# Issuing the last quarter's stores from two engines in a four-sweep recurrent convolution

**Profiler page.** How to read it: one execution, slowest core, us unless ns; L and a number is a source line. 1 busy time by engine, 2 the same in 40 slices (tenths; PEclk the granted TensorE clock), 3 DMA queues, 4 the chain that set the end, 5 groups by cost and what they waited for, 6 DMA issues and landing times. The chain is left out here.

```text
span 2936.3 us, 64263 instructions
## 1 busy us (share of the span) xinstructions
PE 2681.1 (91%) x24218; PEld 2456.0 (84%) x24218; DVE 1676.2 (57%) x4892; ACT 702.4 (24%) x1589; POOL 313.9 (11%) x217
## 2 busy tenths in 40 slices
PE   4698766579999999999999979999999999999995
PEld 1272222279999999999999979999999999999995
DVE  8726799934444444666666663444444466666664
ACT  2435555460004555000000006000555400000000
POOL 0000188800000000000012200000000000002220
PEclk9798987789999999999999989999999999999998
DMA  8400099999000000000008969900000000000997
GB/s 357 191 4 1 26 265 285 258 272 96 0 0 0 0 0 0 0 0 0 0 0 93 127 95 273 98 0 0 0 0 0 0 0 0 0 0 6 107 127 102
DMA packets 898709, 204.45 MB, mean 70 GB/s; under 512 B 793568, under 2 KB 892000, under 8 KB 892384
## 3 DMA queue, kind: packets, MB, share of 16 engines
q1 hardware_dynamic: 898656, 203.73, 35.3%
HBM read 136.60 MB, written 67.11 MB: 69 GB/s over the span
## 5 line engine op out<-in xcount | busy, mean ns | idle before, releaser
L1122 PE MATMUL bank<-line,taps 128*128 128x128 f32 x20320 | 2273.5, 274 | 37.0 <-DVE line L1157 35.3
L1122 PEld LDWEIGHTS bank<-line,taps 128*128 128x128 f32 x20320 | 2272.7, 191 | 37.7 <-DVE line L1157 35.6
L1145 DVE SCALAR_TENSOR_TENSOR line<-bank,y 128x128 f32<-128x128 f32 x2032 | 675.5, 332 | 1059.3 <-PE bank L1122 1056.1
L1147 DVE SCALAR_TENSOR_TENSOR y<-bank,y 128x128 f32 (+1 forms) x1520 | 566.1, 372 | 0.0
L1102 ACT ACTIVATE y<-fresh 64x128 f32 (+1 forms) x1024 | 325.6, 318 | 709.6 <-DVE fresh L1147 703.6
L996 POOL TENSOR_TENSOR y<-y,res 128x1024 f32<-128x1024 f32 x48 | 113.7, 2409 | 2155.0 <-DVE y L1147 2050.0
L1091 ACT ACTIVATE y<-y,gn_bias,gn_scale x128 | 93.7, 802 | 614.1 <-DMA y<-x_rows 612.0
L785 PE MATMUL bank<-z,c 128*128 128x512 f32 x256 | 151.1, 746 | 75.7 <-DVE x L924 72.8
L785 PEld LDWEIGHTS bank<-z,c 128*128 128x128 f32 x256 | 58.4, 239 | 167.7 <-DVE x L924 98.0
L1147 DVE SCALAR_TENSOR_TENSOR fresh<-bank,y 128x128 f32<-128x128 f32 x512 | 143.9, 281 | 0.1
L848 POOL TENSOR_TENSOR x<-x,half 128x512 f32<-128x512 f32 x96 | 119.5, 1275 | 2.9 <-DVE x L919 2.9
(11 more groups left out here) (138 smaller groups left out, 565.1 us busy)
## 6 DMA issues: line engine op xcount, KB each, us to landing
xb<-in_x SPq DMA_DIRECT2D x16, 2048.0 KB, 17.4
xc<-in_x SPq DMA_DIRECT2D x32, 1024.0 KB, 10.0
x_rows<-x SPq DMA_DIRECT2D x64, 512.0 KB, 8.7
y<-x_rows SPq DMA_DIRECT2D x32, 1024.0 KB, 11.6
res<-x_rows SPq DMA_DIRECT2D x128, 256.0 KB, 6.3
out<-y SPq DMA_DIRECT2D x48, 512.0 KB, 10.9
out<-y SPq DMA_DIRECT2D x32, 160.0 KB, 3.9
out<-y SPq DMA_DIRECT2D x16, 128.0 KB, 2.7
```

The costliest lines, as they stand in the source:

```text
L1122: last = nc.tensor.matmul(sums(c, sweep, parity), taps[:, sweep * SHIFTS + d, :], line[:, c, :, d:d + W2], start=(d == 0), stop=(d == SHIF ...
L1145: nc.vector.scalar_tensor_tensor(out=inner(line, c), in0=sums(c, sweep, parity), scalar=0.0, in1=src, op0=ALU.max, op1=ALU.add).then_inc(l ...
L1147: nc.vector.scalar_tensor_tensor(out=dst, in0=sums(c, sweep, parity), scalar=0.0, in1=src, op0=ALU.max, op1=ALU.add).then_inc(y_ready[c], 1)
```

**Old kernel.**

| what | value |
|---|---|
| median of 3 runs | 2937.34 us |
| profiled execution, its own time | 2938.1 us |
| span of the profile | 2936.3 us |
| TensorE (PE) busy | 2681.1 us, 91% |
| VectorE (DVE) busy | 1676.2 us, 57% |
| ScalarE (ACT) busy | 702.4 us, 24% |
| GpSimd (POOL) busy | 313.9 us, 11% |
| stores of the last quarter, 64 / 128 / 160 KB | 2.2 / 2.7 / 3.9 us from issue to landing |

**Computes.**

```python
def step(prev, xi):
    new = xi + relu(_slice_conv(prev, K, pad))   # 9 taps along the line, 64 -> 64 channels
    return new, new
y = _sweep(y, kernel_td, ...); y = _sweep(y, kernel_dt, ..., reverse)   # rows, down and up
y = _sweep(y, kernel_lr, ...); y = _sweep(y, kernel_rl, ..., reverse)   # columns, right and left
x = x + _L1_conv_ref(_gn(x), ...)
```

**Patch.**

`store` is lifted out of SyncE's program so that either engine can call it, and takes the row parities that it is to store. In the first half SyncE stores parity 0 of group 0 and ScalarE parity 1; SyncE then waits for the stores of the other quarters and of group 0 and loads the next half's first 16 rows, before it stores group 1. Groups 1 to 3 of the first half stay whole on SyncE. In the second half each of the four groups is split by parity between the two.

```diff
+        def store(engine, s, side, i0, i1, done, parts):
+            for hp in parts:
+                for p in range(PAIRS):
+                    dst = out[2 * p + s].rearrange("c (i a) w -> a c i w", a=2)
+                    engine.dma_start(dst[hp, :, i0:i1, side * SIDECOLS:(side + 1) * SIDECOLS],
+                                 y[hp * C:(hp + 1) * C, BLOCK:].rearrange("p (i b w) -> p b i w", b=HB, w=W)
+                                 [:, p, i0:i1, side * SIDECOLS:(side + 1) * SIDECOLS]).then_inc(done, 16)
...
-                    store(s, side, 0, H2, side_out)
+                    store(sp, s, side, 0, H2, side_out, [0, 1])
...
-                    store(s, 0, i0, i1, group_out[g])
+                    store(sp, s, 0, i0, i1, group_out[g], [0, 1] if s + 1 < HALVES and g > 0 else [0])
                     if s + 1 < HALVES:
-                        if g == 1:
+                        if g == 0:
                             sp.wait_ge(side_out, 16 * STORES * len(HIDDEN) * (s + 1))
-                        if g >= 1:
+                            reuse(s, 0)
+                        if g >= 2:
                             reuse(s, g - 1)
...
+                for g in range(1 if s + 1 < HALVES else len(GROUPS)):
+                    act.wait_ge(group_added, s * len(GROUPS) + g + 1)
+                    store(act, s, 0, *GROUPS[g], group_out[g], [1])
```

More of the change, by code:

```diff
@@ L1036, in load_res @@
                                 .then_inc(res_in[side % 2], 16)
[L1038 to L1044, removed]
             def reuse(s, g):
```

**Estimate beforehand.** At the turn and the tail TensorE has nothing to do and nothing overlaps, so each microsecond there counts in the total. Turn 6.4 plus tail 2.3 gives 8.7 us saved, hence 2928.6 us, likely between 2925 and 2933.

**After the run.** Change in run time: -0.32%.

| | before | after |
|---|---|---|
| median, 8 runs each | 2937.55 us | 2928.19 us |
| range | 2935.87 to 2939.28 us | 2925.26 to 2929.43 us |
| span of the profile | 2936.3 us | 2925.6 us |

The ratio is 0.9968, with a 95% interval of 0.9957 to 0.9978: the kernel became faster by 0.32%, or 9.4 us between the medians.

The account below looks back on a forecast made before the run.

Parts of the forecast that it names:

- The main cause: At the turn, the next half's first loads wait for store issues, not data; they go out about 6.4 us earlier.
- The rival of one common issuing limit: Both engines' stores share one issuing limit: turn gives 3.7 us, tail nothing, time 2933.6 us; chance of within 0.2%: 0.19.
- The slower outcome: At the turn, ScalarE's four group 0 stores land some 10 us after SyncE's, delaying the loads: about 2945 us; chance 0.04.
- The term that was mis-sized: At the turn, the time from the loads' issue to ScalarE's start was expected to stay at 6.5 us.
- The forecast instant of the loads: At the turn, four stores issued by 1749.1, landing about 2.2 us after issue, so group 0's wait ends near 1751.3.
- The tail: End of the program: 4.19 MB of stores at 174 GB/s from the start take 24.1 us, not about 26.4; 2.3 us saved.
- The later loads: In the second half, later loads stay behind as many stores, but row 16 is due some 35 us later; not felt.
- The sum: Over turn and tail: 6.4 + 2.3 = 8.7 us saved, hence 2928.6 us.

**Why the prediction was right, and which term was off.**

Two stretches count here: the turn, from VectorE's first residual add of the last column quarter to the copy of the next half's first line, and the tail, from that add in the second half to the end. Groups 0 to 3 are the 8, 16, 20 and 20 row pairs in which that quarter is added and stored.

**The main cause: the loads had been waiting for SyncE's issues of stores that they do not depend on.** The prediction said that the next half's first rows are held up because SyncE must first issue sixteen stores of 0.67 us each, the last eight of which, group 1's, have nothing to do with those rows. That held, though group 1's stores, twice as large, took about 0.73 us each. Measured from the first residual add at the turn, the loads went out after 12.66 us before the change and after 6.24 us with it: 6.42 us, where 6.4 us had been forecast. With the order changed alone and every store left on SyncE, the loads went out after 8.30 us, the turn between the halves shrank from 22.08 to 16.81 us, and the kernel took 2933.08 us against 2937.33. With the stores shared between two engines but the old order kept, the turn still took 19.24 us. So the order alone gives 5.3 of the turn's 7.3 us, and sharing the stores adds the other 2.0 us on top of it (16.81 to 14.80); taken the other way round, sharing alone gives 2.8 us and the order adds 4.4. What holds the loads now is data: the last stores of group 0 are issued by 1747.71 on SyncE and 1748.02 on ScalarE, and the loads follow at 1749.95, when these have landed.

**The rival of one common issuing limit fell.** The prediction's nearest miss was that SyncE and ScalarE could not issue at the same time, so that sharing would save nothing. In the trace of the kernel after, SyncE issued its four stores in 2.68 us and ScalarE its four in 2.98 us, both from 1745.03 on; 0.67 us each is SyncE's pace when alone. The rates of the DMA engines show the same. Below are the GB/s in 40 equal slices from the first add to the issue of the loads: first before (1745.11 to 1757.77, slices of 0.32 us), then after (1743.71 to 1749.95, slices of 0.16 us).

```profile
GB/s 0 0 0 0 0 0 0 0 125 82 99 108 68 139 42 164 20 180 13 180 22 161 46 132 75 103 197 162 209 159 189 193 150 198 146 206 162 186 195 145
```

```profile
GB/s 0 0 0 0 0 0 0 0 0 0 0 0 0 0 0 0 22 161 183 171 209 200 215 182 202 172 191 195 192 189 186 202 210 213 68 2 0 0 0 0
```

With one queue the engines run dry between the small stores (13, 20, 22 GB/s next to 180), because a 64 KB store takes longer to issue than to move: 0.67 us against 0.38 us, an estimate from its size and 174 GB/s. With two they stay at 160 to 215 GB/s until the group has moved. The Trainium skill says in "DMA: Bandwidth & Descriptors", section "Issuing engines are not separate DMA queues", that DMAs from several engines run on the same 16 DMA engines and that issuing from more of them saves only issue time. The trace agrees with both halves of that: 0.67 us of issue per store was worth saving here, and the full rate near 174 GB/s did not change. The same section of the Trainium skill calls that time usually small beside the DMA itself; beside the estimated 0.38 us of moving, the issue was the longer of the two here.

The slower outcome that the prediction allowed for, ScalarE's stores landing some 10 us after SyncE's, fell too: they landed 2.5 us after issue, SyncE's 2.4 us.

**The term that was mis-sized: from the first load to ScalarE.** The prediction kept this at the 6.5 us of before. It measured 5.60 us, so the turn gave 7.28 us instead of 6.4. In the kernels that keep group 1's stores ahead of the loads it stays at 6.26 to 6.46 us; in those that put the loads first it is 5.56 to 5.65 us. So the loads had a second, smaller wait behind those stores, some 0.8 us after their own issue. Below are the GB/s in slices of 0.2 us from the issue of the first load: before, then after.

```profile
GB/s 205 193 118 205 189 164 92 20 5 56 5 51 154 246 323 384 369 364 369 394 389 369 364 369 379 364 369 374 338 338 343 358 364 358 348 358 338 364 338 364
```

```profile
GB/s 0 0 0 0 0 67 113 123 143 246 297 374 374 369 399 394 384 369 353 302 333 389 379 353 312 343 379 369 353 369 364 348 358 353 343 351 319 258 232 220
```

Before, group 1's stores were still moving for about 1.4 us, and the rate passed 350 GB/s only 3.0 us after the issue; after the change, with no stores ahead, it passed it at 2.2 us. The rate was also nearly nothing (5 to 56 GB/s) for about 1 us between the stores and the loads before the change, and what fills that gap no run shows.

**A step that came out right by errors that cancelled.** The forecast instant of the loads rested on the last of four stores being issued in full and landing 2.2 us later. The profile counts landing from the start of an issue, which makes that 0.67 us too long; but ScalarE issued at 0.75 us per store (2.98 / 4), so its last issue began 0.2 us later, its stores landed after 2.5 us, and the loads followed some 0.2 us behind. That these cancel was luck.

**The tail: 2.3 us forecast, 2.23 us measured.** The reasoning was that two issuers do not halve the 25.86 us of issuing, since the DMA engines are full once the larger groups begin, and that only the first 7 us at 105 GB/s can be filled. Counted from the first issue, the first 7 us moved data at 82 GB/s before and at 150 GB/s with the change (the 105 GB/s belong to a stretch that starts 0.9 us after the first issue); the rest ran at 173 to 179 GB/s before and at 169 to 175 with the change. With the tail shared and the turn untouched the tail went from 30.48 to 28.30 us. With ScalarE taking part in the first two groups alone it took 28.23 us, the same as with all four shared (28.25): the whole gain lies in the beginning, and sharing the later stores is worth nothing.

**The later loads were not felt, as forecast.** The second half took 1138.84 us from its first line to the tail's first add, against 1138.63 before, although its later rows still wait behind stores.

**The sum.** 8.7 us were forecast and 2928.6 us; 9.4 us were measured between the medians and 2928.19 us. Turn and tail give 7.28 + 2.23 = 9.5 us; the difference to the forecast is the mis-sized stretch from the first load to ScalarE.

**What to carry to other kernels.**

Where one engine issues DMAs one after another, look at what stands ahead of the one transfer that the compute waits for: issues that it does not depend on hold it up. What they cost is their issue time less the wait that remains without them. Here eight stores took about 5.8 us to issue, and the loads went out 4.4 us earlier when they were moved behind (12.66 to 8.30), since group 0's landing kept SyncE waiting for another 1.5 us. The stores that then came later cost the second half nothing that can be seen (1138.84 us against 1138.63). In this kernel a second issuing engine paid where a DMA took longer to issue than to move and the DMA engines ran dry between; where they stayed near 174 GB/s, it paid nothing. Read changes of a few microseconds at the stretch that they act on, since a stretch that an edit left alone repeated within 0.1 us here while whole executions of one kernel differed by 3 us.

**What was not expected of the hardware.**

ScalarE's queue was a little slower than SyncE's with the same stores: 2.98 us against 2.68 us for four, issued side by side, and 2.5 us against 2.4 us from issue to landing. The stores of a tail that is bound by the transfers look slower when shared: 160 KB stores took 6.8 us to land with two queues and 3.8 us with one, though the tail was 2.2 us shorter; at the same total rate near 174 GB/s this means more stores in flight at once, an estimated seven instead of four (6.8 and 3.8 us at 174 GB/s, over 160 KB).
